# The last job's output norm on DVE in four combined instructions, with POOL's power beside them

## The chip, the cores and the metric

The kernel runs on one core of a Trainium2 chip. The time is that of the device, in microseconds (us), for one execution of the whole program. Engines: TensorE (PE), VectorE (DVE), ScalarE (ACT), GpSimd (POOL), and SyncE (SP), which issues the DMAs.

## What is computed

The reference is four layers over x of 16 x 128 x 128 (and a context of 16 x 77 x 128), each added to x: cross attention, attention with mixed projections, cross attention with rotary embedding, and a causal attention with a mixture of 8 experts (two chosen per row). The change lies in the end of the last one:

```python
h = jax.nn.relu(jnp.einsum('nd,edf->enf', flat, W1) + b1[:, None, :])
eo = jnp.einsum('enf,efd->end', h, W2) + b2[:, None, :]
moe = jnp.einsum('ne,end->nd', combine, eo)
out = y + layernorm(moe.reshape(b, t, d), ln2_g, ln2_b)
...
x = x + _L1_ffn_ref(_layernorm(x, axis=-1), ...)
```

with `layernorm` being (x - m) * rsqrt(v + eps) * g + b over the last axis of 128.

## The kernel before

The 16 batches are cut into 8 jobs of two (`SPS = 2`); a tile of a job has 128 partitions (rows) and 2 x 128 columns. Five lanes of buffers carry the jobs up to the experts; the experts of job g run one job after the other in a lane of their own. `ORDER`, a string written out by hand, sets the order of all steps; each engine goes through the same list of steps (`STEPS`) and issues its own part of each. Order between engines is kept by semaphores alone.

A job's experts are the steps `moe_start`, 16 times `moe` and `halve`, then `moe_end`, `moe_out` and `store`:

- `moe_end`: TensorE does the last down projections. DVE's `take_up` (L1014) adds an expert's product, weighted, to `acc` (two instructions, one for each batch); then `moments` takes mean and variance of `acc` into `mvF` (L1021, L1024). POOL waits for them and runs `scales`: shift = -mean (L1127), ve = var + eps (L1128), rstd = ve ** -0.5 (L1129, the power, 128 x 2 values), shift = shift * rstd (L1130).
- `moe_out`: ACT computes zF = acc * rstd + shift (`normalise`, L825, two instructions of 128 columns). POOL multiplies zF by the weights g2 into `outb` (L1214) and adds `base` (L1216). `base`, made much earlier in the step `D.cT` (L1198), holds x + y + b2.
- `store`: SP waits for `outb` and issues the job's output DMA (L504). The program ends when all eight stores have landed.

The semaphores of this part: `s_mvF` (mean and variance there), `s_rstdF`, `s_zF`, `s_base`, `s_outb`, `s_store` (16 for each store landed). The steps `moe_end`, `moe_out` and `store` of job 7 are the last of the program. `R("g2")` is a 128 x 128 part of the tile `rw` in SBUF; `acc`, `zF`, `outb`, `base`, `mvF` and `rstdF` are in SBUF too.

Other lines that the prediction uses: L1088 and L1093 (DVE, low halves of the weights, at the start), L1098 and L1101 (DVE, cast of a hidden tile and its low half), L1159 and L1163 (POOL, variance + eps and the power of the layers' norms), L923 (DVE, picking the experts), L994, L1051 (DVE passes over 256 columns), L1196 and L1198 (POOL, `base`).

Of the kernel before, what the change touches and what calls it, by code (L numbers as in the profile page):

```python
# [10 lines left out]
ALU = mybir.AluOpType  # L11
# [6 lines left out]
LANES = 5  # L18
# [6 lines left out]
SPS = 2  # L25
# [162 lines left out]
def build(nc, x, ctx, turned, pack, rows, half, w1, w2, b2, out):  # L188
    with ExitStack() as stack:
# [565 lines left out]
        def _(act):  # L755
# [77 lines left out]
            for g, st in STEPS:  # L833
# [31 lines left out]
                elif kind == "PV" and st[3] == SPS - 1:  # L865
                    _, s, L, i = st
                    act.wait_ge(s_pv, NUMBER[g, st] + 1)
                    if L == "B":
                        act.wait_ge(s_hlC[s], g + 1)
                    act.activation(po[s], bank(g, st[:3] + (0,))[:], ACT.Copy).then_inc(s_read[s], 1)  # L870
                elif kind == "moe_out":
                    act.wait_ge(s_rstdF, g + 1)
                    normalise(zF, acc, rstdF, shiftF).then_inc(s_zF, 1)
                elif kind == "moe_start":
                    after(act, s_zF, g)
                    act.wait_ge(s_accinit, g + 1)
                    act.activation(acc[:].rearrange("p i d -> p (i d)"), bank(g, st)[:, 0:SPS * D], ACT.Copy
                                   ).then_inc(s_acc, 1)
                elif kind == "moe":
                    act.wait_ge(s_up, NUMBER[g, st] + 1)  # L880
                    for m in (1, 0):
                        k = 2 * st[2] + m
                        after(act, s_down, g * UNITS + k + 1 - HRING)
                        act.activation(hT[:, k % HRING, :], bank(g, st)[:, m * W:(m + 1) * W], ACT.Relu,  # L884
                                       bias=P("b1")[:, k:k + 1]).then_inc(s_relu, 1)

        @block.vector
        def _(dve):
# [141 lines left out]
            for g, st in STEPS:  # L1030
# [63 lines left out]
                elif kind == "halve":  # L1094
                    k = 2 * st[2] + 1
                    u = g * ODD + st[2]
                    dve.wait_ge(s_relu, g * UNITS + k)
                    dve.tensor_copy(hhi(u), hT[:, k % HRING, :]).then_inc(s_hhi, 1)  # L1098
                    if g >= LATE:
                        dve.wait_ge(s_hhi, hi_done(u))  # L1100
                        dve.tensor_tensor(hlo(u), hT[:, k % HRING, :],  # L1101
                                          hhi(u), ALU.subtract).then_inc(s_hhi, 1)
                elif kind == "hop":
                    hop_step(g, st)
                elif kind == "moe" and st[2] > 2 and st[2] % 2 == 0:
                    take_up(g, st[2] // 2 - 2)
                elif kind == "moe_end":
                    take_up(g, E1 - 2)
                    take_up(g, E1 - 1)
                    dve.wait_ge(s_acc, (g + 1) * (E1 + 1))  # L1110
                    moments(acc, statsF, mvF).then_inc(s_mvF, 1)

        @block.gpsimd
        def _(pool):
# [10 lines left out]
            def scales(mv_, ve_, rstd_, shift_):  # L1125

                pool.tensor_scalar(shift_[:], mv_[:, :, 0], -1.0, None, ALU.mult)  # L1127
                link(pool.tensor_scalar(ve_[:], mv_[:, :, 1], EPS, None, ALU.add))  # L1128
                link(pool.tensor_tensor(rstd_[:], ve_[:], neghalf[:], ALU.pow))  # L1129
                return pool.tensor_tensor(shift_[:], shift_[:], rstd_[:], ALU.mult)  # L1130

            def ranks(s, E, triL, triU):

# [16 lines left out]
            for g, st in STEPS:  # L1150
# [55 lines left out]
                    pool.tensor_tensor(ylo[s][:], yT[s], yhi[s][:], ALU.subtract).then_inc(s_y16[s], 1)  # L1206
                elif kind == "moe_end":
                    pool.wait_ge(s_mvF, g + 1)
                    scales(mvF, veF, rstdF, shiftF).then_inc(s_rstdF, 1)
                elif kind == "moe_out":  # L1210
                    s = g % LANES
                    pool.wait_ge(s_zF, g + 1)
                    after(pool, s_store, 16 * g)
# [95 lines left out]
```

## Time and profile before

| | us |
|---|---|
| median of 3 runs | 480.44 (479.44 to 483.3) |
| the profiled execution, its time | 480.46 |
| its span, first to last instruction | 478.7 |
| mean granted TensorE clock | 0.967 of full |

The profile is of one execution. Its page gives for each engine the busy time with its share of the span, and the chain of work that ended last, followed back from the last instruction. A timeline row gives the start, the time, engine, line, operation, what is written and read, the shape and how many instructions the row holds; in brackets stand the idle time of the engine before it and what ended it. Instructions of one engine can overlap by some 0.1 us, so two in a row take less than twice one. An instruction that has to wait for access to memory shows this as a longer time.

### The profile page before, as it was taken

The page shows a single profiled execution, that of the slowest core. Times are in us where ns is not written, and L with a number is a line of the kernel's source. Part 1 is how long each engine was busy: PE and PEld are TensorE (multiplying, and loading weights), DVE is VectorE, ACT ScalarE, POOL GpSimd, SP SyncE. Part 2 cuts the span into 40 slices and gives each one's busy share as a digit, 9 for nine tenths or more (in the row PEclk, how much of TensorE's full clock was granted, in tenths as well). Part 3 has the DMA queues.
Part 4 walks back from the last instruction along what each step waited for, and adds up shares of the span by engine and source line. Part 5 has one row for each costly group of instructions (what it writes and reads, how often), then busy time and mean ns, then how long its engine had stood idle before and what let it go on. Part 6 is the DMA issues. An engine that isn't in the chain of part 4 may idle for free.

```text
span 478.7 us, 18876 instructions
## 1 busy us (share of the span) xinstructions
PE 444.1 (93%) x7733; PEld 369.8 (77%) x7733; DVE 347.1 (73%) x1041; ACT 338.6 (71%) x830; POOL 264.2 (55%) x512
## 2 busy tenths in 40 slices
PE   6879988988989999999999999999999999999893
PEld 4646565766666988788888888898898889889793
DVE  2688997887878688698975697757826948456563
ACT  2467777868967876976779868877687585665452
POOL 6794352141238586568474367484455766677302
PEclk9778998989999999999999999999999999999898
DMA  6930000000000000000000000000000000000000
GB/s 188 395 135 2 9 3 9 9 4 3 3 3 14 3 14 3 14 3 3 12 3 15 3 3 1 14 3 2 3 14 3 3 14 3 1 13 2 12 1 12
DMA packets 7948, 11.45 MB, mean 24 GB/s; under 512 B 600, under 2 KB 7224, under 8 KB 7480
## 3 DMA queue, kind: packets, MB, share of 16 engines
q1 hardware_dynamic: 7864, 10.24, 6.4%
q8 instruction: 63, 1.03, 0.9%
q14 instruction: 21, 0.17, 0.1%
HBM read 9.19 MB, written 1.05 MB: 21 GB/s over the span
## 4 chain that ended last, share of the span: by engine, by line
PE 69%; DVE 15%; POOL 4%; ACT 4%; issue 4%; SPq 1%; DMA 1%; POOLq 0%; DVEq 0%; ACTq 0%
PE bk L681 10%; PE bk L670 8%; PE bk L743 5%; PE bk L690 5%; PE bk L745 5%; PE bk L744 5%; DVE m L1083 4%; PE bk L656 4%; PE bk L694 3%; PE bk L649 3%; PE bk L626 2%; ACT w1f L863 2%; PE bk L530 2%; PE bk L590 2%; PE bk L576 2%
## 5 line engine op out<-in xcount | busy, mean ns | idle before, releaser
L884 ACT ACTIVATE hT<-bk,pk 128x256 f32<-128x256 f32 x256 | 107.2, 481 | 38.0 <-PE bk L745 37.2
L863 ACT ACTIVATE w1f<-bk 128x512 f32<-128x512 f32 (+1 forms) x192 | 98.7, 603 | 25.0 <-PE bk L656 24.4
L1203 POOL TENSOR_TENSOR w2f<-hT,w2f 128x256 f16<-128x256 f32 x112 | 75.6, 680 | 65.8 <-DVE w2f L1098 65.8
L1083 DVE TENSOR_REDUCE m<-bk 128x4 f16<-128x512 f32 (+1 forms) x192 | 105.5, 616 | 8.6 <-PE bk L656 8.3
L681 PE MATMUL bk<-w2f,hT 128*128 128x128 f32 x512 | 79.7, 278 | 0.0
L1098 DVE CAST w2f<-hT 128x256 f16<-128x256 f32 x128 | 45.9, 361 | 40.9 <-ACT hT L884 39.9
L743 PE MATMUL bk<-yhi,w1hi 128*128 128x256 f16 x256 | 70.6, 276 | 0.3 <-DVE acc L1014 0.2
L745 PE MATMUL bk<-yhi,w1lo 128*128 128x256 f16 x256 | 70.3, 274 | 0.0
L744 PE MATMUL bk<-ylo,w1hi 128*128 128x256 f16 x256 | 70.2, 274 | 0.0
L681 PEld LDWEIGHTS bk<-w2f,hT 128*128 128x128 f32 x512 | 67.6, 192 | 2.0 <-ACT hT L884 0.3
L670 PE MATMUL bk<-w1f,val 128*32 128x128 f32 (+1 forms) x1536 | 53.1, 281 | 1.2 <-ACT w1f L863 1.1
L656 PE MATMUL bk<-qk 32*128 32x128 f16 (+2 forms) x1536 | 46.1, 215 | 4.5 <-ACT w1f L863 1.9
L670 PEld LDWEIGHTS bk<-w1f,val 128*32 128x32 f32 (+1 forms) x1536 | 40.8, 112 | 9.3 <-issue 4.2
L1014 DVE SCALAR_TENSOR_TENSOR acc<-bk,comb,acc 128x128 f32<-128x128 f32 x128 | 38.4, 341 | 6.5 <-PE bk L694 6.4
L656 PEld LDWEIGHTS bk<-qk 32*128 32x128 f16 (+1 forms) x1536 | 32.8, 98 | 12.6 <-issue 9.0
L690 PE MATMUL bk<-w2hi,w2f 128*128 128x128 f16 x256 | 42.5, 220 | 0.0
L846 ACT ACTIVATE qk<-bk 128x512 f16<-128x512 f32 x72 | 37.8, 601 | 6.6 <-PE bk L626 6.4
L1159 POOL TENSOR_SCALAR ve<-mv 128x2 f32<-128x2 f32 x40 | 9.5, 237 | 54.6 <-DVE mv L1024 54.5
L694 PE MATMUL bk<-w2hi,w2f 128*128 128x128 f16 x256 | 35.3, 219 | 0.4 <-POOL w2f L1203 0.2
L690 PE MATMUL bk<-w2f 128*128 128x128 f16 x192 | 31.7, 219 | 0.0
L743 PEld LDWEIGHTS bk<-yhi,w1hi 128*128 128x128 f16 x256 | 25.7, 100 | 7.8 <-issue 2.9
L1163 POOL TENSOR_TENSOR rstd<-ve,neghalf 128x2 f32<-128x2 f32 x40 | 29.0, 726 | 0.0
(162 smaller groups left out, 971.6 us busy)
## 6 DMA issues: line engine op xcount, KB each, us to landing
w1f<-in_w SPq DMA_DIRECT2D x1, 2048.0 KB, 14.1
w2f<-in_w SPq DMA_DIRECT2D x1, 2048.0 KB, 17.1
pk<-in_pack SPq DMA_DIRECT2D x1, 1690.0 KB, 7.6
xin<-in_x SPq DMA_DIRECT2D x8, 128.0 KB, 2.3
out<-outb SPq DMA_DIRECT2D x8, 128.0 KB, 1.8
ctxT<-in_turned SPq DMA_DIRECT2D x8, 77.0 KB
cin<-in_ctx SPq DMA_DIRECT2D x8, 77.0 KB
hf<-in_half SPq DMA_DIRECT2D x1, 416.0 KB, 9.7
```

The costliest lines, as they stand in the source:

```text
L656: last = mm(o, qs if q_first else ks, ks if q_first else qs, start=q_first and L != "D", stop=L != "D" or t == NT - 1)
L670: last = mm(o[32 * t:32 * t + 32, (2 * i + a) * T:(2 * i + a + 1) * T], val[s][0:nk, m, SHIFT * r:SHIFT * r + 32], probs[0:nk, ring(n, q), ...
L681: last = mm(o[:, i * D:(i + 1) * D], hT[:, k % HRING, i * T:(i + 1) * T], w2f[:, k, :], start=c == 0 and i == 0, stop=False, skip_group_ch ...
L690: mm(o[:, i * D:(i + 1) * D], hi[:, i * T:(i + 1) * T], w, start=False, stop=False, skip_group_check=True)
L694: last = mm(o[:, i * D:(i + 1) * D], lo[:, i * T:(i + 1) * T], w2hi[:, k // 2, :], start=False, stop=c == CH - 1, skip_group_check=True)
L743: mm(o[:, m * W:(m + 1) * W], hi, yhi[s][:], start=True, stop=False)
L744: mm(o[:, m * W:(m + 1) * W], hi, ylo[s][:], start=False, stop=False)
L745: last = mm(o[:, m * W:(m + 1) * W], lo, yhi[s][:], start=False, stop=True)
L863: act.activation(probs[0:nk, ring(n, q), :], bank(g, st, q)[0:nk, :], ACT.Exp, scale=SCALE[L]).then_inc(s_exp, 1)
L884: act.activation(hT[:, k % HRING, :], bank(g, st)[:, m * W:(m + 1) * W], ACT.Relu, bias=P("b1")[:, k:k + 1]).then_inc(s_relu, 1)
L1083: dve.tensor_reduce(m8[s][:, i, NT * q:NT * (q + 1), 0], bank(g, st, q)[:, 0:NT * nk].rearrange("p (t k) -> p t k", t=NT), X_AXIS, ALU.max ...
L1203: pool.tensor_tensor(hlo(u), hT[:, k % HRING, :], hhi(u), ALU.subtract).then_inc(s_hlo, 1)
```

## The change

For the last job alone (g == JOBS - 1) ACT's and POOL's parts of `moe_out` are left out. POOL's part of `moe_end` shrinks to `root` (var + eps and the power). DVE, behind its `moments`, computes zF = (acc - mean) * g2 and then outb = zF * rstd + base, each in two `scalar_tensor_tensor` of 128 columns. The other seven jobs are as before.

```diff
@@ ACT
-                elif kind == "moe_out":
+                elif kind == "moe_out" and g < JOBS - 1:
@@ DVE, moe_end
                     moments(acc, statsF, mvF).then_inc(s_mvF, 1)
+                    if g == JOBS - 1:
+                        dve.wait_ge(s_mvF, g + 1)
+                        dve.wait_ge(s_outb, g)
+                        for i in range(SPS):
+                            last = dve.scalar_tensor_tensor(out=zF[:, i, :], in0=acc[:, i, :], scalar=mvF[:, i, 0:1],
+                                                            in1=R("g2"), op0=ALU.subtract, op1=ALU.mult)
+                        last.then_inc(s_zF, 1)
+                        dve.wait_ge(s_zF, g + 1)
+                        dve.wait_ge(s_base[g % LANES], g // LANES + 1)
+                        dve.wait_ge(s_store, 16 * g)
+                        dve.wait_ge(s_rstdF, g + 1)
+                        for i in range(SPS):
+                            last = dve.scalar_tensor_tensor(out=outb[:, i, :], in0=zF[:, i, :],
+                                                            scalar=rstdF[:, i:i + 1], in1=base[g % LANES][:, i, :],
+                                                            op0=ALU.mult, op1=ALU.add)
+                        last.then_inc(s_outb, 1)
@@ POOL
             def scales(mv_, ve_, rstd_, shift_):
 
                 pool.tensor_scalar(shift_[:], mv_[:, :, 0], -1.0, None, ALU.mult)
+                link(root(mv_, ve_, rstd_))
+                return pool.tensor_tensor(shift_[:], shift_[:], rstd_[:], ALU.mult)
+
+            def root(mv_, ve_, rstd_):
+
                 link(pool.tensor_scalar(ve_[:], mv_[:, :, 1], EPS, None, ALU.add))
-                link(pool.tensor_tensor(rstd_[:], ve_[:], neghalf[:], ALU.pow))
-                return pool.tensor_tensor(shift_[:], shift_[:], rstd_[:], ALU.mult)
+                return pool.tensor_tensor(rstd_[:], ve_[:], neghalf[:], ALU.pow)
...
-                    scales(mvF, veF, rstdF, shiftF).then_inc(s_rstdF, 1)
-                elif kind == "moe_out":
+                    if g == JOBS - 1:
+                        root(mvF, veF, rstdF).then_inc(s_rstdF, 1)
+                    else:
+                        scales(mvF, veF, rstdF, shiftF).then_inc(s_rstdF, 1)
+                elif kind == "moe_out" and g < JOBS - 1:
```

The end of DVE's program, job 7, with the semaphores that each instruction waits for (c_dve and c_pool are an engine's waits on itself). Before:

```order
L1014 SCALAR_TENSOR_TENSOR acc<-bk,comb,acc 128x128 [waits s_acc,s_down]
L1014 SCALAR_TENSOR_TENSOR acc<-bk,comb,acc 128x128
L1021 BN_STATS statsF<-acc 128x6 [waits s_acc]
L1021 BN_STATS statsF<-acc 128x6
L1024 BN_AGGR mvF<-statsF 128x2 [waits c_dve]
L1024 BN_AGGR mvF<-statsF 128x2
L189 UNCONDITIONAL_BRANCH
```

And of the changed kernel, at the same place:

```order
L1021 BN_STATS statsF<-acc 128x6
L1024 BN_AGGR mvF<-statsF 128x2 [waits c_dve]
L1024 BN_AGGR mvF<-statsF 128x2
L1116 SCALAR_TENSOR_TENSOR zF<-acc,mvF,rw 128x128 [waits s_outb,s_mvF]
L1116 SCALAR_TENSOR_TENSOR zF<-acc,mvF,rw 128x128
L1124 SCALAR_TENSOR_TENSOR outb<-zF,rstdF,base 128x128 [waits s_store,s_rstdF,s_base2,s_zF]
L1124 SCALAR_TENSOR_TENSOR outb<-zF,rstdF,base 128x128
L189 UNCONDITIONAL_BRANCH
```

DVE has four instructions more, behind everything that it had; what stands ahead of them has not moved.

The end of POOL's program, job 7. Before:

```order
L1198 TENSOR_TENSOR base<-wc,rw 128x256 [waits s_outb,c_pool]
L1127 TENSOR_SCALAR shiftF<-mvF 128x2 [waits s_mvF]
L1128 TENSOR_SCALAR veF<-mvF 128x2
L1129 TENSOR_TENSOR rstdF<-veF,neghalf 128x2 [waits c_pool]
L1130 TENSOR_TENSOR shiftF<-shiftF,rstdF 128x2 [waits c_pool]
L1214 TENSOR_TENSOR outb<-zF,rw 128x256 [waits s_store,s_zF]
L1216 TENSOR_TENSOR outb<-outb,base 128x256 [waits s_base2,c_pool]
L189 UNCONDITIONAL_BRANCH
```

Of the changed kernel (its lines stand some 20 further down in the file: L1218 is the old L1198, L1149 the old L1128, L1150 the old L1129):

```order
L1239 TENSOR_TENSOR outb<-outb,base 128x256 [waits s_base1,c_pool]
L1216 TENSOR_TENSOR wc<-xin,qk 128x256 [waits s_y2]
L1218 TENSOR_TENSOR base<-wc,rw 128x256 [waits s_outb,c_pool]
L1149 TENSOR_SCALAR veF<-mvF 128x2 [waits s_mvF]
L1150 TENSOR_TENSOR rstdF<-veF,neghalf 128x2 [waits c_pool]
L189 UNCONDITIONAL_BRANCH
```

POOL keeps two of its last six instructions; those ahead of them are the same. ACT's program loses its last two (L825); TensorE's and SP's are the same.

## Rows read from the trace of the kernel before

**Rows 1.** The page: busy time of DVE; the chain that ended last, by engine.

```profile
PE 444.1 (93%) x7733; PEld 369.8 (77%) x7733; DVE 347.1 (73%) x1041; ACT 338.6 (71%) x830; POOL 264.2 (55%) x512
...
PE 69%; DVE 15%; POOL 4%; ACT 4%; issue 4%; SPq 1%; DMA 1%; POOLq 0%; DVEq 0%; ACTq 0%
```

**Rows 2.** Timeline of DVE from 470 us: start, us, what [idle before].

```profile
470.77 0.61 DVE L1014 SCALAR_TENSOR_TENSOR acc<-bk,comb,acc 128x128 f32<-128x128 f32 x2 [0.67 <-PE bk L694]
471.41 0.49 DVE L1021 BATCH_NORM_STATS2 statsF<-acc 128x6 f32<-128x128 f32 x2
471.93 0.25 DVE L1024 BATCH_NORM_AGGREGATE mvF<-statsF 128x2 f32<-128x6 f32 x2
```

**Rows 3.** Timeline of POOL from 470 us.

```profile
472.27 0.24 POOL L1127 TENSOR_SCALAR shiftF<-mvF 128x2 f32<-128x2 f32 x1 [21.48 <-DVE mvF L1024]
472.57 0.22 POOL L1128 TENSOR_SCALAR veF<-mvF 128x2 f32<-128x2 f32 x1
472.87 0.71 POOL L1129 TENSOR_TENSOR rstdF<-veF,neghalf 128x2 f32<-128x2 f32 x1
473.66 0.19 POOL L1130 TENSOR_TENSOR shiftF<-shiftF,rstdF 128x2 f32<-128x2 f32 x1
474.84 0.72 POOL L1214 TENSOR_TENSOR outb<-zF,rw 128x256 f32<-128x256 f32 x1 [0.99 <-ACT zF L825]
475.64 0.72 POOL L1216 TENSOR_TENSOR outb<-outb,base 128x256 f32<-128x256 f32 x1
```

**Rows 4.** Timeline of ACT from 470 us.

```profile
473.88 0.88 ACT L825 ACTIVATE zF<-acc,shiftF,rstdF 128x128 f32<-128x128 f32 x2 [4.73 <-POOL shiftF L1130]
```

**Rows 5.** Timeline of SP from 470 us (SPq: issue of a DMA).

```profile
476.45 0.37 SPq L504 DMA_DIRECT2D out<-outb  x1
```

**Rows 6.** The view of line L504, the eight stores: issue to landing.

```profile
DMA to landing us min/median/max: 1.8/1.8/3.0
```

**Rows 7.** Views of three lines: ns min/median/max, first and last start.

```profile
L1014 DVE SCALAR_TENSOR_TENSOR acc<-bk,comb,acc x128: 317/341/352, 161.5 to 471.0; 128x128 f32<-128x128 f32 x128
...
L994 DVE TENSOR_TENSOR xn<-bk,rden x24: 423/424/425, 55.2 to 423.9; 128x256 f32<-128x256 f32 x24
...
L1051 DVE TENSOR_TENSOR wc<-wc,rw x8: 411/420/885, 138.6 to 429.4; 128x256 f32<-128x256 f32 x8
```

**Rows 8.** Timelines of DVE and POOL from 448.2 us.

```profile
448.57 0.83 DVE L1101 TENSOR_TENSOR w2f<-hT,w2f 128x256 f16<-128x256 f32 x1
449.32 0.81 DVE L1098 CAST w2f<-hT 128x256 f16<-128x256 f32 x1
...
448.31 0.81 POOL L1216 TENSOR_TENSOR outb<-outb,base 128x256 f32<-128x256 f32 x1
449.08 0.90 POOL L1196 TENSOR_TENSOR wc<-xin,qk 128x256 f32<-128x256 f32 x1
450.06 0.72 POOL L1198 TENSOR_TENSOR base<-wc,rw 128x256 f32<-128x256 f32 x1
```

**Rows 9.** Timelines of DVE and POOL from 128.5 us.

```profile
128.59 0.66 DVE L1093 TENSOR_TENSOR w2f<-w2f,w2hi 128x512 f16<-128x512 f32 x1
...
128.76 0.57 POOL L1159 TENSOR_SCALAR ve<-mv 128x2 f32<-128x2 f32 x1 [7.97 <-DVE mv L1024]
```

**Rows 10.** Timelines of DVE and POOL from 28.5 us.

```profile
28.68 1.12 DVE L1088 TENSOR_TENSOR w1lo<-w1f,w1hi 128x512 f16<-128x512 f32 x1 [0.30 <-ACT w1hi L851]
...
29.21 1.16 POOL L1163 TENSOR_TENSOR rstd<-ve,neghalf 128x2 f32<-128x2 f32 x1
```

**Rows 11.** Timelines of DVE and POOL from 22.3 us.

```profile
22.82 0.17 DVE L923 SCALAR_TENSOR_TENSOR picked<-rank,lexp 128x8 f32<-128x8 f32 x1
...
22.42 0.72 POOL L1163 TENSOR_TENSOR rstd<-ve,neghalf 128x2 f32<-128x2 f32 x1
```

**Rows 12.** The page, DMA queues: packets, MB, share of 16 engines.

```profile
q8 instruction: 63, 1.03, 0.9%
```

**Rows 13.** Waits of TensorE: line, waited for, us in total, times, longest.

```profile
PE bk L656 <- issue: 0.6, 1, 0.6
```

## The prediction

> **What bounds the kernel now.** The page comes first. TensorE's lines carry 69% of the chain that ended last, POOL's 4% and ACT's 4% [rows 1]; so nearly all of the time is matmul work that the change leaves alone, and the question is only what stands behind the last matmul. For that I read the timelines of the last 9 us, engine by engine. DVE takes up the last expert's products (two instructions, 0.61 us together), takes the statistics, and ends with the mean and variance at 471.93 + 0.25 = 472.18 [rows 2]. POOL starts 0.09 later and runs four small instructions until 473.66 + 0.19 = 473.85 [rows 3]. ACT normalises from 473.88 to 473.88 + 0.88 = 474.76 [rows 4]. POOL comes back at 474.84 for two passes over 256 columns, which end at 475.64 + 0.72 = 476.36 [rows 3]. SP issues the store at 476.45 [rows 5], which lands 1.8 us later [rows 6], and the program ends at 478.7. No two of these pieces overlap, and TensorE has nothing left: every us between 472.18 and 476.45, 4.27 us in all, is on the path that sets the end. All other jobs' output norms lie beside matmuls and aren't touched.
>
> **What the change takes away.** For the last job alone: POOL's L1127 (0.24) and L1130 (0.19), ACT's two L825 (0.88), POOL's L1214 and L1216 (0.72 each), and the two hand-overs POOL to ACT (0.03) and ACT to POOL (0.08). What stays on POOL is the small L1128 (0.22) and the power L1129 (0.71).
>
> **What it adds.** DVE gets four instructions of 128 columns. Two, (acc - mean) * g2, need only the statistics and can lie beside POOL's power. Two, z * rstd + base, must wait for it.
>
> - Price of one. The trace has no such instruction with both tensors in SBUF. The nearest is L1014, same operation and size, one tensor in PSUM: 341 ns, and 0.61 us for two in a row, since the second starts 0.27 after the first [rows 2, 7]. Whether SBUF makes it dearer can be bounded: at 256 columns L994 reads PSUM and SBUF in 424 ns, L1051 two SBUF tensors in a median 420 [rows 7]. So I take 0.34 for one and 0.61 for a pair. The upper bound for a pair is ACT's 0.88 [rows 4], the lower 0.60.
> - Waits. Within DVE a wait on its own previous result costs 0.03 (471.41 + 0.49 to 471.93 [rows 2]). Where an instruction waited for two things (L1214, for zF and the earlier store) the gap was 0.08 [rows 3, 4]. So I take 0.07 for each of DVE's two new waiting places; if each further condition costs 0.04, the four conditions of the second one may add another 0.08, and one at the first 0.04, and I keep 0.12 for the upper end. None of the other conditions is late: base for this job was written by L1198 at 450.06, the last store but one followed L1216, which ended at 449.12 [rows 8], and the slowest store landed in 3.0 us [rows 6].
> - Collision. POOL's L1149 (the old L1128) starts at 472.27 as L1127 did, and DVE's first new instruction at 472.18 + 0.07 = 472.25. Both read SBUF. What happens then is to be seen elsewhere in this trace. DVE's L1101 came while POOL's L1216 ran (448.31 to 449.12) and took 0.83 where 0.42 is normal for two SBUF tensors of this size; it ended 0.28 after POOL. POOL's L1196 came next and ended at 449.98, 0.58 after L1101 had; and DVE's L1098, already queued, ended 0.15 after that [rows 8]. So they take turns, instruction by instruction, and the one that was held has some 0.14 less than its own length left when it is let go (0.42 - 0.28). The short L1159, held by L1093 (ends 129.25), ended 0.08 after it [rows 9]. A power held by L1088 (ends 29.80) ended at 30.37, 0.57 after it [rows 10]. But once the power is under way, a two-tensor instruction of DVE isn't held: L923 took 0.17 inside one [rows 11].
>
> **The sum.** DVE's first new instruction 472.25 to 472.59. POOL's L1149, held by it, ends 0.08 later, 472.67. DVE's second, held by that, ends 0.34 - 0.14 = 0.20 later, 472.87. POOL's power, held by that, ends 0.57 later, 473.44. DVE's second pair starts at 473.51 and ends at 474.12. SP takes 0.09 as before (476.36 to 476.45): the store is issued at 474.21 in place of 476.45, which is 2.24 us earlier. Nothing behind it changes, so the span goes from 478.7 to 476.4. The profiled execution took 480.46 us, 1.8 more than its span, and stands on the median of the runs shown (480.44). 480.46 - 2.24 = **478.2 us**, 0.47% less.
>
> ACT's and POOL's earlier queues lose nothing that anyone waits for: both removed pieces were the last of their engine. DVE's four are the last of its queue too, so nothing stands behind them but SP's store. The first pair is costed at nothing since it lies beside POOL's 0.93 us; without that cover it would cost 0.61.
>
> The Trainium skill (SBUF — State Buffer, section on SBUF's two separate sides) says that a DVE instruction with two SBUF inputs and a POOL instruction that reads SBUF lock a shared port pair, and that whichever starts first keeps it for its whole instruction. The turns at 449 us bear that out for full-size passes; the 0.17 us beside a power speaks against "the whole instruction" for the power. By the rule taken at its hardest this change would be the third case below, 478.5.
>
> **The rivals.**
>
> 1. Turns as in the sum: 478.2. Chance 0.58.
> 2. No collision, for instance since DVE starts late enough that POOL reads first: L1149 ends at 472.49, the power runs 472.57 to 473.28, the second pair 473.35 to 473.96, the store goes at 474.05. Gain 2.40, 478.1. For it: the power needs its two columns only briefly [rows 11]. Against: 0.02 us separate the two starts, and every start that fell into a long two-tensor instruction was held [rows 9, 10]. Chance 0.16.
> 3. Fully serial: DVE keeps SBUF for both of its first pair, to 472.25 + 0.61 = 472.86, L1149 ends at 472.94, the power after the usual gap of 0.08 at 473.73, the second pair at 474.41, the store goes at 474.50. Gain 1.95, 478.5. For it: DVE's pair has no wait between its two, so the second starts before the first ends. Against: L1098 also started before L1101 ended, and POOL was let in between [rows 8]. Chance 0.18. With a pair at 0.88 and the 0.12 of waits, 474.89 and a gain of 1.56: 478.9, the mechanism's upper end.
> 4. The change brings less than it says, since the store lands later: with 3.0 in place of 1.8 us [rows 6] the gain is 2.24 - 1.2 = 1.0, 479.4. Against: the store meets no other transfer in either kernel. Chance 0.05.
> 5. Slower: DVE's last four instructions and their waits make its program longer, and stand in a piece of code that isn't there yet when DVE gets to it. Price: the instruction queue moved 63 packets in 0.9% of 16 engines' 478.7 us, 1.1 us each [rows 12]; the longest gap that the trace puts down to "issue" is 0.6 on TensorE [rows 13]. It turns the sign only above 2.24 us, more than two packets' time one after the other, with nothing hidden; with three, 3.3 us, it would be 478.2 + 3.3 = 481.5. The trace shows no such stall on any of DVE's 1041 instructions [rows 1]. Chance 0.03.
>
> **How the numbers follow.** The mechanism alone gives 478.0 to 478.9. The runs of before lie between 479.44 and 483.3, 1.0 below and 2.9 above their median, with no change at all, so the measured median of the changed kernel may be off by about as much as the lower of these on the fast side and somewhat more on the slow side: 478.1 - 1.0 = 477.1 to 480.4, which takes in rivals 1 to 4 and leaves out the fifth and a median as high as the slowest run. About 1% is what a measurement of this kernel can tell from no change. Faster by over 1% would be below 475.6, 4.8 us less: more than the whole 4.27 us that the stretch holds, so only a drift between runs gives it, 0.02. Slower by over 1% is above 485.2: 0.02. Within 1%: 0.96.
>
> **What would show it.** Step by step in the profile after: ACT's last instruction is a relu (L884) before 470; DVE's first pair starts at about 472.25, if the last mean and variance end at 472.18 again; POOL's power ends 1.1 (no collision), 1.26 (turns) or 1.55 us (serial) after them; DVE's second pair takes 0.61; the store is issued 2.0 us after the variance in place of 4.27. L1149 at 0.22 would say that there was no collision, near 0.40 turns, near 0.67 serial. The prediction is wrong if the stretch before 472 has another length, if a new gap of "issue" stands ahead of DVE's pair, or if the second pair costs more than 0.9.

## The result, and the profile after

The changed kernel takes 476.64 us (median of 22 runs; 21 of them lie between 474.97 and 479.83, and one, in which the mean granted clock was 0.555 of full, took 704.26 and is left out of the ratio). In the same sessions the kernel before takes 478.85 (22 runs, 476.81 to 483.61). The ratio of the two is 0.9949, with an interval of 0.9926 to 0.9972: 0.5% faster, or 2.2 us between the medians (the interval is 1.3 to 3.5 us). The forecast was 0.47% and 2.24 us less. But it was given as a time, 478.2 with a range of 477.1 to 480.4, and 476.64 lies below that range. So there are two questions: whether the 2.2 us come from where the prediction said, and why the time of the kernel before, from which the difference was taken, was 1.6 us too high.

The engines' busy times and the head of the chain on the page after:

```profile
span 478.0 us, 18875 instructions
...
PE 442.2 (93%) x7733; PEld 369.5 (77%) x7733; DVE 347.9 (73%) x1045; ACT 337.5 (71%) x828; POOL 263.3 (55%) x508
...
PE 66%; DVE 16%; POOL 4%; DMA 4%; ACT 4%; issue 3%; SPq 2%; POOLq 0%; DVEq 0%
```

DVE has four instructions more, ACT two and POOL four less, TensorE the same. The timelines of DVE, POOL and SP at the end, which answer to [rows 2], [rows 3] and [rows 5] (start, us, what, and in brackets the idle time before it and what ended it):

```profile
472.87 0.49 DVE L1021 BATCH_NORM_STATS2 statsF<-acc 128x6 f32<-128x128 f32 x2
473.39 0.25 DVE L1024 BATCH_NORM_AGGREGATE mvF<-statsF 128x2 f32<-128x6 f32 x2
473.68 0.61 DVE L1116 SCALAR_TENSOR_TENSOR zF<-acc,mvF,rw 128x128 f32<-128x128 f32 x2
475.04 0.61 DVE L1124 SCALAR_TENSOR_TENSOR outb<-zF,rstdF,base 128x128 f32<-128x128 f32 x2 [0.74 <-POOL rstdF L1150]
...
473.73 0.38 POOL L1149 TENSOR_SCALAR veF<-mvF 128x2 f32<-128x2 f32 x1 [21.42 <-DVE mvF L1024]
474.20 0.71 POOL L1150 TENSOR_TENSOR rstdF<-veF,neghalf 128x2 f32<-128x2 f32 x1
...
475.74 0.37 SPq L504 DMA_DIRECT2D out<-outb  x1
```

The last variance is there at 473.39 + 0.25 = 473.64, and the store is issued at 475.74: 2.10 us behind it, where it was 4.27 before. That is 2.17 us off the path. Yet this profile's span is only 0.7 us shorter than that of before (478.0 for 478.7), since the variance itself comes 1.46 us later (473.64 for 472.18). Nothing that the change touches lies ahead of it. (The prediction had named a stretch before 472 of another length as a sign of being wrong.) From here on I call the time from the last variance to the issue of the last store "the stretch", and the time of the last variance "the level". The stretch is the same to 0.01 us in every profile with this end of the program, the level is not. Behind the issue nothing changed: 478.0 - 475.74 = 2.26 us to the end, and 478.7 - 476.45 = 2.25 before.

### The profile page after: what moved, and what is told of

It reads as the page before. It is cut to its first block, busy times and chain, and to the rows that moved or that the text cites. A ratio compares the mean times of both kernels' runs of the same rounds, so it can differ in the third digit from the quotient of the medians.

```text
span 478.0 us, 18875 instructions
## 1 busy us (share of the span) xinstructions
PE 442.2 (93%) x7733; PEld 369.5 (77%) x7733; DVE 347.9 (73%) x1045; ACT 337.5 (71%) x828; POOL 263.3 (55%) x508
## 4 chain that ended last, share of the span: by engine, by line
PE 66%; DVE 16%; POOL 4%; DMA 4%; ACT 4%; issue 3%; SPq 2%; POOLq 0%; DVEq 0%
PE bk L681 10%; PE bk L670 8%; PE bk L743 5%; DVE m L1083 5%; PE bk L690 5%; PE bk L745 5%; PE bk L744 5%; PE bk L656 4%; DMA w1f<-in_w 3%; PE bk L694 3%; PE bk L649 3%; PE bk L626 2%; ACT w1f L863 2%; PE bk L590 2%; PE bk L576 2%
## 5 line engine op out<-in xcount | busy, mean ns | idle before, releaser
L649 PE MATMUL bk<-hl,hf 32*128 32x128 f16 (+1 forms) x768 | 27.9, 219 | 0.9 <-ACT hl L810 0.7
```

## The experiments on the stretch

Five kernels, one profile of each, with the stretch read from it. `...` in the cuts of code stands for lines left out.

**DVE's first pair left out.**

```diff
-                        for i in range(SPS):
-                            last = dve.scalar_tensor_tensor(out=zF[:, i, :], in0=acc[:, i, :], scalar=mvF[:, i, 0:1],
-                                                            in1=R("g2"), op0=ALU.subtract, op1=ALU.mult)
-                        last.then_inc(s_zF, 1)
-                        dve.wait_ge(s_zF, g + 1)
+                        dve.wait_ge(s_zF, g)
```

> The changed kernel with DVE's first pair (zF = (acc - mean) * g2) left out; the second pair then reads an older zF. Measured is the stretch from the end of the last mean and variance (L1024) to the issue of the last store: 4.27 us before, 2.10 after the change. Theory (an instruction of DVE with two SBUF tensors holds POOL's small L1149 until it ends): L1149 falls from 0.38 to 0.22, the power ends 1.10 us behind the variance in place of 1.26, the stretch is 1.10 + 0.13 + 0.61 + 0.09 = 1.93. Rival (0.38 is what L1149 costs when it is POOL's first instruction after a long idle time, whatever DVE does): L1149 stays at 0.38, the stretch at 2.10. Time of one run: within its scatter of that of the changed kernel.

Timelines of DVE, POOL and SP of this kernel:

```profile
469.62 0.25 DVE L1024 BATCH_NORM_AGGREGATE mvF<-statsF 128x2 f32<-128x6 f32 x2
471.11 0.61 DVE L1120 SCALAR_TENSOR_TENSOR outb<-zF,rstdF,base 128x128 f32<-128x128 f32 x2 [1.24 <-POOL rstdF L1146]
...
469.96 0.22 POOL L1145 TENSOR_SCALAR veF<-mvF 128x2 f32<-128x2 f32 x1 [21.07 <-DVE mvF L1024]
470.26 0.71 POOL L1146 TENSOR_TENSOR rstdF<-veF,neghalf 128x2 f32<-128x2 f32 x1
...
471.81 0.37 SPq L504 DMA_DIRECT2D out<-outb  x1
```

This kernel leaves out the mean and the weights g2, so that its output is not the right one; it serves for the timing alone. POOL's variance + eps takes 0.22 again, the power ends at 470.97, 1.10 behind the variance (469.87), and the stretch is 1.94. So the 0.16 us by which L1149 is longer in the changed kernel are DVE's pass beside it, and not a slow start after idle time, which is as long here (21.07).

**The first pair done twice.**

```diff
-                        for i in range(SPS):
-                            last = dve.scalar_tensor_tensor(out=zF[:, i, :], in0=acc[:, i, :], scalar=mvF[:, i, 0:1],
+                        for n in range(2 * SPS):
+                            i, dst = n % SPS, (base[0], zF)[n // SPS]
+                            last = dve.scalar_tensor_tensor(out=dst[:, i, :], in0=acc[:, i, :], scalar=mvF[:, i, 0:1],
```

> The changed kernel with DVE's first pair done twice (the first two results go to a tile that nobody reads), so that DVE passes with two SBUF tensors follow one another from 0.04 to about 1.19 us behind the variance, over the start of POOL's power. Theory (turns, instruction by instruction; the power needs SBUF only for a moment at its start): the power is let in between two passes, takes about 0.71 to 0.85 and ends 1.26 to 1.4 behind the variance, no pass is held for the power's length, and the stretch from variance to store issue stays at 2.1 to 2.25 us. Rival 1 (POOL is held for as long as DVE has such passes queued): L1149 or the power ends behind the fourth pass, 1.19 + 0.57 = 1.76 or later, the stretch is 2.6 or more. Rival 2 (a POOL instruction holds SBUF to its end, the power for 0.71): the third pass takes about 0.9, the four passes end at about 1.75, the second pair starts then, the stretch is about 2.5.

Timelines of DVE, POOL and SP:

```profile
468.71 0.25 DVE L1024 BATCH_NORM_AGGREGATE mvF<-statsF 128x2 f32<-128x6 f32 x2
468.99 0.61 DVE L1117 SCALAR_TENSOR_TENSOR base<-acc,mvF,rw 128x128 f32<-128x128 f32 x2
469.52 0.61 DVE L1117 SCALAR_TENSOR_TENSOR zF<-acc,mvF,rw 128x128 f32<-128x128 f32 x2
470.35 0.61 DVE L1125 SCALAR_TENSOR_TENSOR outb<-zF,rstdF,base 128x128 f32<-128x128 f32 x2 [0.22 <-POOL rstdF L1151]
...
469.05 0.38 POOL L1150 TENSOR_SCALAR veF<-mvF 128x2 f32<-128x2 f32 x1 [21.07 <-DVE mvF L1024]
469.51 0.71 POOL L1151 TENSOR_TENSOR rstdF<-veF,neghalf 128x2 f32<-128x2 f32 x1
...
471.05 0.37 SPq L504 DMA_DIRECT2D out<-outb  x1
```

The store was issued at 471.05, 2.09 behind the variance (468.96): two passes more cost nothing. POOL was let in after the first of four queued passes, so rival 1 (held while DVE has such passes queued) falls; and the third pass, which started 0.01 after the power, is not held by it, nor is the fourth: both pairs take the 0.61 of an undisturbed pair, and the power takes its own 0.71. Rival 2 falls too. The Trainium skill (SBUF — State Buffer, section on SBUF's two separate sides) says that of a DVE instruction with two SBUF inputs and a POOL instruction that reads SBUF, whichever starts first keeps the shared ports for its whole length. These rows agree for the small POOL instruction (here L1150, L1149 in the changed kernel), which came 0.06 behind the start of DVE's first pass and took 0.38, and disagree for the power, beside which two DVE passes ran for 0.61 of its 0.71 us.

**The first pair behind the power**, that is, the wait for s_rstdF moved ahead of it.

```diff
+                        dve.wait_ge(s_rstdF, g + 1)
                         for i in range(SPS):
                             last = dve.scalar_tensor_tensor(out=zF[:, i, :], in0=acc[:, i, :], scalar=mvF[:, i, 0:1],
...
-                        dve.wait_ge(s_rstdF, g + 1)
```

> The changed kernel with DVE's first pair moved behind the wait for the power: the same four instructions, none of them beside POOL. Theory (the cover of POOL's work hides the first pair, less a collision of 0.16): L1149 0.22, the power ends 1.10 behind the variance, then 0.13 + 0.61 + 0.03 + 0.61 + 0.09 make the stretch 2.57 us, 0.47 more than the 2.10 of the changed kernel. Rival (the order of the pair is worth nothing, since both compete for SBUF): 2.1 to 2.2.

Timelines of DVE, POOL and SP:

```profile
472.36 0.25 DVE L1024 BATCH_NORM_AGGREGATE mvF<-statsF 128x2 f32<-128x6 f32 x2
473.84 0.61 DVE L1117 SCALAR_TENSOR_TENSOR zF<-acc,mvF,rw 128x128 f32<-128x128 f32 x2 [1.24 <-POOL rstdF L1150]
474.49 0.61 DVE L1124 SCALAR_TENSOR_TENSOR outb<-zF,rstdF,base 128x128 f32<-128x128 f32 x2
...
473.00 0.71 POOL L1150 TENSOR_TENSOR rstdF<-veF,neghalf 128x2 f32<-128x2 f32 x1
...
475.20 0.37 SPq L504 DMA_DIRECT2D out<-outb  x1
```

The stretch is 475.20 - 472.61 = 2.59, expected 2.57. Laying the pair beside POOL is worth 0.49 us. The rows also price the waits: the first pair, which waits for three semaphores of which POOL's power comes last, starts 0.13 behind the power (473.71 to 473.84), and the second, which waits for three as well, but of which DVE's own result comes last, 0.04 behind it (474.45 to 474.49).

**One part alone: DVE does POOL's two passes, ACT and POOL keep the rest.**

```diff
...
+                        dve.wait_ge(s_zF, g + 1)
+                        link(dve.tensor_tensor(outb[:], zF[:], R("g2").unsqueeze(1).to_broadcast((128, SPS, D)),
+                                               ALU.mult))
+                        dve.tensor_tensor(outb[:], outb[:], base[g % LANES][:], ALU.add).then_inc(s_outb, 1)
...
-                elif kind == "moe_out":
+                elif kind == "moe_out" and g < JOBS - 1:
```

> One part of the change alone: POOL's shift and ACT's normalise stay as before, and DVE does POOL's last two passes over 256 columns, zF * g2 and + base, in place of POOL. Theory (the pieces of this stretch simply add up): as before up to ACT's end, 2.58 us behind the variance, then 0.13 + 0.42 + 0.03 + 0.42 + 0.09 = 1.09, a stretch of 3.67, so that 0.60 of the change's 2.17 us come from the faster engine and 1.57 from combining and overlap. Rival (DVE's passes cost as much as POOL's 0.72, as L1101 did beside POOL at 449 us): 4.27.

Timelines of DVE and SP:

```profile
470.19 0.25 DVE L1024 BATCH_NORM_AGGREGATE mvF<-statsF 128x2 f32<-128x6 f32 x2
473.15 0.43 DVE L1117 TENSOR_TENSOR outb<-zF,rw 128x256 f32<-128x256 f32 x1 [2.71 <-ACT zF L825]
473.61 0.43 DVE L1119 TENSOR_TENSOR outb<-outb,base 128x256 f32<-128x256 f32 x1
...
474.13 0.37 SPq L504 DMA_DIRECT2D out<-outb  x1
```

The stretch is 474.13 - 470.44 = 3.69, expected 3.67. So the faster engine for the last two passes gives 0.58 of the 2.17 us. The other 1.59 are 1.10 for combining (3.69 - 2.59, the kernel with no pair beside POOL) and 0.49 for laying the first pair beside POOL: mean and weight go in one pass beside POOL, and rstd and base in one pass behind it, so that ACT's 0.88, a hand-over and POOL's two shift instructions are gone.

**The first pair held back until POOL's variance + eps is done**, made after the other four, since the 0.16 us looked avoidable.

```diff
-                        dve.wait_ge(s_mvF, g + 1)
                         dve.wait_ge(s_outb, g)
+                        dve.wait_ge(s_veF, 1)
...
-                        root(mvF, veF, rstdF).then_inc(s_rstdF, 1)
+                        pool.tensor_scalar(veF[:], mvF[:, :, 1], EPS, None, ALU.add).then_inc(s_veF, 1)
+                        pool.wait_ge(s_veF, 1)
+                        pool.tensor_tensor(rstdF[:], veF[:], neghalf[:], ALU.pow).then_inc(s_rstdF, 1)
```

> The changed kernel with DVE's first pair held back until POOL's L1149 (variance + eps) is done, by a semaphore of its own, so that this pair meets the start of the power in place of L1149. It disputes one step of my sum: the power, held by a pass of DVE with two SBUF tensors, ends 0.57 us behind that pass. If it is held so: L1149 takes 0.22 and ends 0.31 behind the variance, DVE's first pass runs from 0.35 to 0.69, the power wants to start at 0.39 and ends at 0.69 + 0.57 = 1.26, the stretch from variance to store issue is 2.10 us again. If the power isn't held: it ends at 1.10 and the stretch is 1.94.

Timelines of DVE, POOL and SP:

```profile
472.42 0.25 DVE L1025 BATCH_NORM_AGGREGATE mvF<-statsF 128x2 f32<-128x6 f32 x2
473.08 0.61 DVE L1117 SCALAR_TENSOR_TENSOR zF<-acc,mvF,rw 128x128 f32<-128x128 f32 x2 [0.42 <-POOL veF L1231]
...
472.75 0.22 POOL L1231 TENSOR_SCALAR veF<-mvF 128x2 f32<-128x2 f32 x1 [21.39 <-DVE mvF L1025]
473.06 0.71 POOL L1233 TENSOR_TENSOR rstdF<-veF,neghalf 128x2 f32<-128x2 f32 x1
...
474.60 0.37 SPq L505 DMA_DIRECT2D out<-outb  x1
```

The stretch is 474.60 - 472.67 = 1.93 to 1.94: the whole collision is gone, and all of the pair still lies beside the power. The expectation "ends at 1.10 if it isn't held" came true, but the run doesn't decide what it was meant to: the power started at 473.06, 0.02 ahead of DVE's pass, not in the middle of it. Whether a power that comes into a running pass is held, as it was behind L1088 [rows 10], stays open for this place. In the changed kernel the power did start inside a pass of DVE (474.20, the pair ends at 474.29) and took its own 0.71; but with only 0.09 us of the pass left, this doesn't settle it: behind L1088 the power ended 0.57 after the pass, 0.14 less than its own length, so a pass that ends within 0.14 us would delay it by nothing. The pair itself started 0.11 behind POOL's variance + eps (472.97 to 473.08), with two conditions.

## The experiments on the level

**The changed kernel again.**

> The changed kernel itself, beside the kernel before on one chip. Theory of the level (the distance to my range came from the level of both kernels, which moves with the landing of the weights and with the stretches in which TensorE's granted clock is at half; the tail's gain is fixed): the time lies 1.5 to 3 us under that of the kernel before in the same session, median of the changed kernel 475.5 to 477.5, single runs spread over 3 to 4 us, while the stretch from variance to store issue is 2.10 us again. Rival (the change speeds up something in the body too): a profile whose last variance lies more than 3.5 us earlier than the 472.18 of before in every run, with the same clock rows.

476.68 us (12 runs, 474.65 to 479.12) beside 478.56 of before (27 runs, 477.28 to 482.71), ratio 0.9955 (0.9933 to 0.9977). The stretch in its profile was 475.12 - 473.03 = 2.09. So the result repeats, and single runs of either kernel spread over 4 to 5 us.

Where does this come from? Two profiles with very different levels, before (472.18) and the four-pass kernel (468.96), have the same instructions up to the last variance. In the view of the tiles rden and mvF (ns min/median/max, first and last start), before first, then the four-pass kernel, then the changed kernel:

```profile
L993 DVE RECIPROCAL rden<-bk x24: 335/354/360, 54.8 to 423.5; 128x32 f32<-128x32 f32 x24
L1024 DVE BATCH_NORM_AGGREGATE mvF<-statsF x16: 149/166/182, 191.8 to 472.0; 128x2 f32<-128x6 f32 x16
```

```profile
L993 DVE RECIPROCAL rden<-bk x24: 335/354/359, 55.2 to 420.7; 128x32 f32<-128x32 f32 x24
L1024 DVE BATCH_NORM_AGGREGATE mvF<-statsF x16: 148/166/183, 189.0 to 468.8; 128x2 f32<-128x6 f32 x16
```

```profile
L993 DVE RECIPROCAL rden<-bk x24: 335/353/359, 56.1 to 425.1; 128x32 f32<-128x32 f32 x24
L1024 DVE BATCH_NORM_AGGREGATE mvF<-statsF x16: 148/166/183, 193.3 to 473.5; 128x2 f32<-128x6 f32 x16
```

From the first L993 to the first L1024 before takes 137.0 us, the changed kernel 137.2, the four-pass kernel 133.8; from there to the last L1024 they take 280.2, 280.2 and 279.8. Ahead of the first L993 the changed kernel is 1.3 us later than before. The windows view shows what the two middle parts differ in (columns: stretch, its length, busy time and count of PE, PEld, DVE, ACT and POOL, then the granted clock as a share of 2.4 GHz, DMA share and GB/s). Before:

```profile
76.00:86.00 10.00, 9.04 (x244) 6.37 (x236) 7.39 (x22) 7.78 (x18) 2.74 (x5) 0.90 0.01 2
...
101.00:112.00 11.00, 10.23 (x212) 8.07 (x212) 8.50 (x16) 7.97 (x18) 1.99 (x4) 0.84 0.01 3
...
447.00:456.00 9.00, 9.00 (x84) 7.92 (x83) 6.60 (x17) 6.13 (x17) 3.12 (x4) 0.83 0.05 15
```

The changed kernel:

```profile
76.00:86.00 10.00, 9.05 (x212) 6.07 (x207) 7.35 (x23) 8.19 (x19) 2.75 (x5) 0.83 0.05 11
...
101.00:112.00 11.00, 9.63 (x208) 7.41 (x200) 8.80 (x20) 7.92 (x19) 2.92 (x6) 0.84 0.01 3
...
447.00:456.00 9.00, 9.00 (x79) 7.69 (x78) 5.34 (x13) 5.72 (x15) 4.04 (x6) 0.81 0.05 15
```

The four-pass kernel:

```profile
76.00:86.00 10.00, 9.05 (x246) 6.38 (x235) 8.43 (x23) 8.80 (x20) 2.75 (x5) 1.00 0.01 3
...
101.00:112.00 11.00, 10.14 (x249) 7.90 (x237) 8.56 (x18) 9.51 (x21) 2.21 (x5) 1.00 0.01 3
...
447.00:456.00 9.00, 8.94 (x100) 8.35 (x98) 7.24 (x22) 5.26 (x13) 0.89 (x2) 1.00 0.06 16
```

In the profile of before the granted clock falls to its lower level (1.2 GHz) near 75, 102 and 447 us, and in that of the changed kernel near 76, 103 and 448; in the four-pass kernel it stays at 2.4 GHz. From 70 to 76 us, around the first place, TensorE was busy for 4.60 us in before, with a granted clock of 0.88, and for 4.65 in the four-pass kernel, with 1.00: the same instructions are granted the full clock in one execution and not in another. Between these two profiles the parts with the falls differ by 3.2 + 0.4 = 3.6 us.

Two profiles alone could differ by more than the clock, but all fourteen, of the kernels of this document, sort the same way. From the first L993 to the first L1024 takes 137.0 to 137.4 us in the five with both early falls, 135.2 to 136.3 in the three with one fall in this part, and 133.8 to 135.1 in the six with none; from there to the last L1024 it takes 280.2 in all six with the late fall and 279.7 to 279.9 in the eight without. By the means of these groups the two early falls are worth 2.7 us and the late one 0.4, together 3.1. The runs without a profile agree: of 63 later runs of the kernel before, the 33 with a mean granted clock of 0.972 or less have a median of 479.44, the 19 with 0.980 or more one of 477.60.

**Extra matmuls where TensorE waits.**

All are of 256 columns, on constants: four ahead of the first scores of layers B and C in each of the five lanes, and ten ahead of the last job's experts, 50 in all (7783 matmuls for 7733).

```diff
                     if i == 0:
+                        if g == 0 and L in "BC":
+                            fill(take_bank(pe, g, st), 4)
                         on_act, on_dve = evicted(NUMBER[g, ("stack", s, L)])
...
-                    pe.wait_ge(s_read[s], read(g // LANES, "D.cT"))
                     o = take_bank(pe, g, st)
+                    if g == JOBS - 1:
+                        fill(o, 10)
+                    pe.wait_ge(s_read[s], read(g // LANES, "D.cT"))
```

> The changed kernel with extra matmuls on constants into banks that are about to be overwritten, in places where TensorE waits: four of 256 columns ahead of the first scores of layers B and C in the first round of each lane, ten ahead of the last job's experts. They keep TensorE busy ahead of the three places (74.6, 101.9 and 446.6 us in the profile of before) where its granted clock fell to half. Theory (these falls, worth 1.5, 1.4 and 0.4 us by the distance between profiles with and without them, make most of the spread): the granted clock stays at full from 60 us on, the times of single runs lie closer together, and the median is 0.5 to 2 us under that of the changed kernel; the extra matmuls cost at most 10 x 4 x 0.11 = 4.4 us plus 1.1 if none of them lay in idle time. Rival (the falls are not what sets the level): spread and median as for the changed kernel, or slower by the cost of the extra matmuls.

> The changed kernel with the extra matmuls on constants once more, for its median and its spread. Theory (the falls of the granted clock behind 60 us set most of the level's spread): a median 0.5 to 1.5 us under the 476.7 of the changed kernel, no run above 479, the profile's clock at full from 60 us on. Rival: median 476.5 to 477, as the changed kernel.

> The kernel before with the same extra matmuls, and nothing of the change. Theory (level and tail are independent): it lies 0.5 to 1.5 us under the kernel before and 2.2 us above the changed kernel with them, so 477.2 to 478.2; the stretch from variance to store issue stays 4.27. Rival (the change and the clock's falls have to do with each other): the distance between the two kernels with the extra matmuls is under 1.5 or over 3 us.

| kernel | us (runs, lowest to highest) | ratio to before (interval) |
|---|---|---|
| changed | 476.68 (12, 474.65 to 479.12) | 0.9955 (0.9933 to 0.9977) |
| changed, extra matmuls, same session | 475.56 (10, 474.60 to 478.75) | 0.9937 (0.9912 to 0.9963) |
| changed, extra matmuls, another chip | 475.96 (8, 473.46 to 476.72) | 0.9920 (0.9890 to 0.9949) |
| before with extra matmuls, that chip | 477.96 (12, 476.64 to 481.62) | 0.9969 (0.9942 to 0.9996) |

In the profile of the first kernel with them the clock stayed up at all three places (windows view, same columns):

```profile
76.00:86.00 10.00, 9.49 (x250) 6.69 (x242) 8.51 (x23) 8.80 (x20) 2.75 (x5) 1.00 0.02 5
...
101.00:112.00 11.00, 10.14 (x251) 7.96 (x240) 8.66 (x18) 9.51 (x21) 2.31 (x5) 1.00 0.01 3
...
447.00:456.00 9.00, 8.94 (x101) 8.35 (x100) 7.33 (x21) 5.38 (x14) 1.40 (x2) 1.00 0.06 16
```

and the parts from L993 (here L997) to the first and last variance took 134.4 and 279.9 us, 2.6 and 0.3 less than in before. In all four profiles of kernels with the extra matmuls the clock is full from 60 us on. In the medians they are worth some 1.1 us (476.68 to 475.56) and 1.25 (479.21 to 477.96). The first of these is not clear of the noise (the two intervals in the table overlap), the second just is (its interval ends at 0.9996). The distance between the two kernels with them is 477.96 - 475.96 = 2.0 us, and the stretch of the kernel before is 474.34 - 470.06 = 4.28 with them, 4.27 without:

```profile
469.81 0.25 DVE L1028 BATCH_NORM_AGGREGATE mvF<-statsF 128x2 f32<-128x6 f32 x2
...
474.34 0.37 SPq L504 DMA_DIRECT2D out<-outb  x1
```

So the stretch doesn't depend on the clock's falls, and the medians fit that. What I expected of the spread came in one session (473.46 to 476.72) and not in the others (474.60 to 478.75, and 476.64 to 481.62 for the kernel before). With the extra matmuls, too, the long runs have the low clock: the 481.62 and 480.86 of the kernel before came with a mean of 0.970 and 0.971, its other ten runs (476.64 to 478.6) with 0.978 to 0.986. Whether their clock fell behind 60 us or ahead of it is not known, as no such run has a profile. Part of what is left lies in the first 55 us: the first L993 moves between 53.2 and 56.1 us in the profiles of kernels with this load order, and there, too, the clock differs. From 15 to 45 us the mean granted clock was 0.98 in the profile with 53.2 and 0.80 in that of before (54.8). But it was 0.83 in that of the changed kernel with 56.1, so the clock doesn't explain all of this, and nothing here separated it further.

**The first weights in two loads, and later.** The first of these splits the load of w1 and lets ACT's casts wait for their own half:

```diff
-            sp.dma_start(w1f[:], w1).then_inc(s_w1in, 16)
+            for n in range(2):
+                h = slice(n * UNITS * 64, (n + 1) * UNITS * 64)
+                sp.dma_start(w1f[:, h], w1[:, h]).then_inc(s_w1in[n], 16)
...
-                    act.wait_ge(s_w1in, 16)
+                    act.wait_ge(s_w1in[2 * st[2] // SPLITS], 16)
```

> The changed kernel with the first expert weights (2 MB) loaded by two DMAs of half the columns, each with its own semaphore, so that ACT's first casts wait for the first half alone. Before, ACT waited 0.8 us for the whole load in the profile of before (it landed 14.1 us after its issue, at 24.2) and 3.7 us in the profile of after (16.4, at 26.5). Theory A (the landing sets the level of the first 45 us): ACT's wait for the load goes to 0 and the median falls by 0.5 to 1.5 us. Theory B (the clock's stretches set it and the landing is hidden): no change that can be measured, ACT's wait gone all the same.

The second issues it behind w2:

```diff
-            sp.dma_start(w1f[:], w1).then_inc(s_w1in, 16)
             for dst, src in ((w2f, w2), (b2f, b2)):
                 sp.dma_start(dst[:], src).then_inc(s_moe, 16)
+            sp.dma_start(w1f[:], w1).then_inc(s_w1in, 16)
```

> The changed kernel with the load of the first expert weights issued behind that of the second ones, which delays its landing by some 4 to 8 us. Theory A (the landing sets the level of the start): DVE's scores at about 85 us and everything behind them come later by most of this delay. Theory B (it is hidden): ACT's wait grows but the time at 85 us, with the same clock rows, moves by under 0.5 us. In both the stretch from variance to store issue stays 2.10 us.

In two loads: 476.47 us (10 runs, ratio 0.9949, 0.9918 to 0.9979), as the changed kernel, and ACT's wait for the load is gone. Yet the first L993 (here L995) stands at 56.1 us in its profile, as in that of the changed kernel, where ACT had waited 3.7 us for the load. Issued later: one run of 482.13, with this row in the view of the tile rden and a wait of ACT for the load of 7.0 us:

```profile
L993 DVE RECIPROCAL rden<-bk x24: 335/354/358, 59.7 to 427.8; 128x32 f32<-128x32 f32 x24
```

The load was issued at 11.34 and landed 18.7 us later, at 30.0, which is 3.5 us behind its landing in the changed kernel's profile (26.5), and the first L993 is 3.6 us behind (59.7 for 56.1). So in this one run the late landing passes straight through. With the usual order its part stays open. Without any wait for the load the median is the same as that of the changed kernel in the same session (476.47 for 476.68). But the chain of the changed kernel's profile runs through this load (DMA 4%, before 1%), and the profile of the kernel with two loads had the lower clock at the start (0.72 from 15 to 45 us, for 0.83), so that its 56.1 doesn't show that the wait cost nothing.

**Both pieces together**: extra matmuls, and the first pair behind POOL's variance + eps.

> The changed kernel with DVE's first pair held back until POOL's variance + eps is done, and with the extra matmuls: both pieces that gained in the earlier runs. Stretch from variance to store issue 1.94 us as in that run (2.10 in the changed kernel, 4.27 before), granted clock at full from 60 us on, median 475 to 476, ratio to the kernel before 0.991 to 0.995. Rival (the extra matmuls gain nothing on the whole): median 476.5, ratio 0.995.

475.32 us (12 runs, 474.04 to 479.42) beside 478.56, ratio 0.9934 (0.9907 to 0.9960). The stretch in its profile (view: timelines of DVE and SP) is 470.04 - 468.10 = 1.94:

```profile
467.85 0.25 DVE L1029 BATCH_NORM_AGGREGATE mvF<-statsF 128x2 f32<-128x6 f32 x2
...
470.04 0.37 SPq L505 DMA_DIRECT2D out<-outb  x1
```

It has the lowest median of all the kernels with several runs, 1.3 us under the changed kernel's 476.64, but the intervals of the two ratios overlap, so that "faster than the changed kernel" is shown for the stretch (0.16 us in the profile) and only probable for the whole.

## Why the prediction was right and wrong

- **Only the last stretch changes, and all of it is on the path.** Right: 2.24 us were forecast, and 2.17 came in the profiles. That the medians lie 2.2 apart as well is partly luck, as their interval is 1.3 to 3.5.
- **Two passes of DVE take 0.61.** Right, for both pairs, with both tensors in SBUF (0.35 each).
- **The waits cost 0.07 each.** The first took 0.04 (473.64 to 473.68), but it isn't on the path, as POOL's work beside it ends later. The second took 0.13 (474.91 to 475.04), and this 0.06 is most of the 0.07 us by which the stretch (2.10) is longer than in the sum (2.03). The term that was too small is the hand-over from POOL to DVE, for which the prediction had no row. Its reason, 0.04 for each further condition, is not what the runs show: three conditions cost 0.04 where DVE's own result came last, and two, three and four cost 0.11, 0.13 and 0.13 where POOL's did.
- **The collision: turns.** Half right. L1149 was held to 0.08 behind DVE's first pass and took 0.38, forecast 0.40. The rest of the chain of holds (DVE's second pass held by L1149, the power by that pass) added nothing that can be seen. DVE's pair took 0.61, the length of an undisturbed one; held as forecast it would have taken 0.62, so this can't tell. The step that failed is "POOL's power, held by that, ends 0.57 later": the power ran its own 0.71 from 0.09 behind L1149. The forecast had left out this usual gap between two POOL instructions, and had put a hold in its place (0.20 + 0.57 = 0.77 behind L1149, 0.09 + 0.71 = 0.80 measured). So 1.26 us for the power's end, 1.27 measured, came out right in part by luck. The four-pass kernel shows that of the power and a DVE pass that starts 0.01 behind it neither holds the other. That this is so because the power reads only two columns is my guess, and no run tests it.
- **Beside POOL the first pair costs nothing, without that cover 0.61.** Nearly: 0.49 by experiment. Without the pair there, POOL is 0.16 faster, and what is added is the pair and a wait, 0.65.
- **The time.** This is what missed. The step that failed is "480.46 - 2.24" together with "the measured median may be off by about as much as the lower of these": I took one profile and three runs for the level, and the distance of 1.0 us from their median down to the lowest of three for the fast side. 22 runs of before have their median at 478.85, 1.6 lower, and reach down to 476.81, 3.6 below the 480.44. 478.85 - 2.24 would have been 476.6, beside the measured 476.64. The profile of before had the clock fall at all three places, which by the fourteen profiles is worth some 3.1 us against one with no fall. The page showed the falls (the row PEclk has an 8 in the slices at those times); that other executions go without them, only more runs could show. The sentence that about 1% is what a measurement of this kernel can tell was too careful as well: 22 runs of each told 0.5% from nothing.
- **The rivals.** No collision (2) is what the changed kernel would be with one wait moved: a stretch of 1.94, where the rival's own sum gives 474.05 - 472.18 = 1.87. Fully serial (3) didn't happen even with four passes queued; its upper end, 478.9, counts only one of the two pairs at 0.88, and with both it would be 479.2, which changes neither the range nor the outcome. No later landing (4) and no stall for code (5) is seen: the end comes 2.26 us behind the issue, as before, and DVE's gaps behind the variance are 0.04 us and the wait for POOL.

## What to carry to other kernels

At the end of a program, where nothing overlaps any more, sums of rows hold to a few hundredths of a us: there, count hand-overs between engines and passes over the data, fold mean with weight and rstd with the residual, and give an engine the part that doesn't need the slow scalar while another computes it. Forecast such a change as a difference; for its time, first ask how far the unchanged kernel moves from run to run and what in the profile (here the granted clock and a load) can make it move. Where a small instruction on the path meets a pass of the other engine, let the small one go first, if its result starts something long: here that took 0.16 us off the stretch.

## What the runs showed of the hardware that I had not expected

- A POOL instruction of two columns that starts 0.05 us behind a DVE pass with two SBUF tensors is held by it (0.22 becomes 0.38). But of a power of 0.71 us and DVE passes that started 0.01 and 0.02 us behind it, neither took longer than alone.
- The same instructions are granted the full clock in one execution and the lower level in another; three such places make some 3.1 us of 479 by the fourteen profiles, more than the whole change. With 50 small extra matmuls the clock was up at all three in each of four profiles.
- What a wait costs DVE goes by whose result comes last, more than by the number of conditions: 0.03 to 0.04 us behind its own (with up to three conditions), 0.10 to 0.14 behind POOL's (with two to four), 0.12 behind ACT's (473.03 to 473.15 in the kernel in which ACT keeps its part).
